# Second expert layer: every expert's rows by one-hot products on chip instead of gathers

## The chip, the cores and the metric

The kernel runs on the eight cores of one Trainium2 chip, one program for all of them. Each core works on its own 256 tokens (queries) of one of two sequences of 1024 tokens. The metric is the device time of the slowest core in microseconds.

A core has TensorE (PE, matrix products into PSUM banks), VectorE (DVE), ScalarE (ACT), GpSimd (POOL) and SyncE (SP, which mostly issues DMAs). Each works through its own queue in order, and they wait for each other at semaphores.

## The reference

A block of three layers, each added to its input: half of an expert layer, attention, and half of the same expert layer again. Layer norms stand ahead of each.

```python
x = x + 0.5 * _L0_ffn_ref(_layernorm(x), gate_up_proj, down_proj, router_w)
x = x + _L0_attn_ref(_layernorm(x), w_qkv, w_out, b_out)
x = x + 0.5 * _L0_ffn_ref(_layernorm(x), gate_up_proj, down_proj, router_w)
```

The expert layer has 8 experts of hidden size 352 on rows of 512. For each token the two largest of 8 router probabilities are kept and normalised to a sum of one; every chosen expert computes `silu(gate) * up @ down` and the results are added with these weights. All in float32.

## The kernel before

Work in float32 precision is done as three products of split operands: each operand has a high part (written by ScalarE as a copy in the format fp32r) and a low part (the rest, subtracted by VectorE), and high by high, high by low and low by high are added in PSUM.

The first expert layer (`m == 0`) runs on all 1024 tokens of a sequence, the second (`m == 1`) on the core's own 256. Only the second is touched here, and only how the rows of an expert come to TensorE.

**Routing of the second layer.** The normalised rows of the 256 tokens lie on chip as two tiles of 128 (`h_tile(1, t)`), and SyncE also stores them to the DRAM tensor `h_rows`. `dispatch(1)` on TensorE and `route(1)` on VectorE compute the logits, each token's two experts, and its place among the tokens of each expert (`place`, a number that is 4096 or more where the expert was not chosen). For each expert VectorE writes a mark of rows (`mark_rows`, into `at_row`), TensorE multiplies it with the token numbers (`table`), and VectorE makes from that the two lists (`list_rows`): `token_row`, which row of `h_rows` each place takes, and `result_row`, where its result goes in `y_rows`.

**A front** brings the 128 places of an expert as columns into PSUM bank 0 (`ROWS_BANK`). For experts 1 to 7 it is: GpSimd gathers the listed rows from `h_rows` into one of three buffers of `rows` by an indirect DMA, and TensorE's `front` transposes them in 4 instructions. Expert 0 has no gather. VectorE's `in_first` holds, for each of the 256 tokens, a 1 at its place (equal to `iota`) and 0 elsewhere, and `front_by_products` multiplies the two tiles of normalised rows with it: 4 chunks by 2 tiles, 8 full-precision products (each shows as two records in a profile). In either case ScalarE then copies the high part (`rowsT_hi`) and VectorE subtracts the low part (`rowsT_lo`).

**The order of an iteration.** `run_blocks` goes over the experts; in iteration `i` each engine's queue holds, in this order (`start` and `finish` of each engine):

- TensorE: front of expert i+1, gate half of i (`gate`, 12 products), transposes of the activations of i-1 (`back_acts`), up half of i (`up`), the table of expert i+4 while there is one, results of i-1 (`back_y`, 9 products). In iteration 0 the front of expert 1 stands between the gate half and the up half.
- ScalarE: high part of front i+1, first two quarters of the high part of the gate and up weights of i+1, sigmoid product of gate i, high part of the activations of i-1, other two quarters, high part of the down weights of i, copy of the results of i-1.
- VectorE: low part of front i+1, low part of the second quarter of the weights, mark of rows i+4, low part of the activations of i-1, low parts of the third and fourth quarter, product of expert i, list of i+4, low part of the down weights of i.
- GpSimd: gather of expert i+3, low part of the first quarter of the weights of i+1 (`lower`), scatter of the results of i-1. The first three gathers stand ahead of the loop.
- SyncE: loads of weights for later experts.

The last two experts' results stay on chip and are added through products with `is_kept`, marks that VectorE writes after the loop. A sweep behind the loop serves experts with over 128 tokens on a core; its own gathers are not touched.

The class `Blocks` decides which buffer each expert's rows take: `rows_slot` is a number of a buffer, or `None` for an expert whose front is by products.

Of the kernel before, what the change touches and what calls it, by code (L numbers as in the profile page):

```python
# [28 lines left out]
ALU = mybir.AluOpType  # L29
# [7 lines left out]
P = 128  # L37
# [5 lines left out]
FAR = 4096.0  # L43
SHORT = 32

IDENT, IOTA, ROW, TILE_ROW, SLOT_ROW, PICK, CONSTS = 0, 128, 256, 257, 265, 273, 281


class Blocks:
# [8 lines left out]
    def __init__(self, experts, tiles):  # L58
        self.plain, self.sweep = [], []
        self.slot, self.bank, self.rows_slot = {}, {}, {}  # L60
        for m, kb in enumerate(tiles):
            plain = [(m, e, k) for e in range(experts) for k in ((2, 0, 1) if m == 0 else (0,))]
            sweep = [(m, e, k) for e in range(experts) for k in range(2 if m == 0 else 1, kb)]
            for i, b in enumerate(plain):
                self.slot[b], self.bank[b], self.rows_slot[b] = i % 2 if m else b[2], i % 2, i % 3
            if m:

                self.rows_slot[plain[0]] = None
            self.plain.append(plain)
            self.sweep.append(sweep)  # L70
# [43 lines left out]
def macaron_block(nc, x, w_gu, w_dn, w_router, w_attn, b_out, consts, key_blocks, h_rows, y_rows, out):  # L114
# [139 lines left out]
    with ExitStack() as ctx:  # L254
# [38 lines left out]
        with ExitStack() as moe:  # L293
# [26 lines left out]
            gu_raw += [h_more[:].rearrange("p t d -> p (t d)"), x_sb[:, QT:TT, :].rearrange("p t d -> p (t d)")[:, 0:GU_COLS]]  # L320
            in_first, *is_kept = (h_more[:, n, 0:QT * P].rearrange("p (t r) -> p t r", r=P) for n in range(1 + KEPT))
            logits = sb(moe, "logits", [P, TT, NE])
# [34 lines left out]
            not_far = sb(moe, "not_far", [P, 1])  # L357
            first_place = sb(moe, "first_place", [P, QT, 1])
            token_row = sb(moe, "token_row", [P, NE, KBMAX], U32)
# [422 lines left out]
        def _(pool):  # L782
            def gather(b):
                m, e, k = b
                rows_of_block = SHORT if blocks.short(b) else P

                pool.wait_ge(lists_ready, m * NE + e + 1)
                if blocks.rows_free[b]:
                    pool.wait_ge(rows_full, blocks.n[blocks.rows_free[b]])
# [423 lines left out]
        def _(dve):  # L1213
# [63 lines left out]
            def route(m):  # L1277
# [32 lines left out]
                if m:  # L1310
                    v.tensor_copy(first_place[:], place[:, ts, 0:1])
                v.tensor_scalar(block_bits[:, ts, :], place[:, ts, :], P.bit_length() - 1, None, ALU.logical_shift_right)
                link(v.tensor_scalar(row_bits[:, ts, :], place[:, ts, :], P - 1, None, ALU.bitwise_and))
                if m:

                    v.tensor_tensor(in_first, first_place[:].to_broadcast([P, QT, P]), iota.unsqueeze(1).to_broadcast([P, QT, P]),
                                    ALU.is_equal).then_inc(first_marked, 1)
                v.tensor_copy(in_row[:, ts, :], row_bits[:, ts, :])
# [3 lines left out]
                if m:  # L1322
                    place_rows(m, slice(1, NE))
                link(v.tensor_copy(counts_f[:], totals))
                link(v.tensor_tensor(is_past[:, :, 0:KB], const[:, SLOT_ROW:SLOT_ROW + KB].unsqueeze(1).to_broadcast([P, NE, KB]),
# [15 lines left out]
                if m == 0:  # L1341
                    split_gu(0)

            def place_rows(m, es):
# [155 lines left out]
            def start(i, before):  # L1500
# [16 lines left out]
                for e in table_at(1, i):  # L1517
                    list_rows(1, e)

                if i == 3:  # L1520
# [305 lines left out]
        def _(pe):  # L1826
# [92 lines left out]

            def front(b):  # L1920
                slot, many = blocks.rows_slot[b], SHORT if blocks.short(b) else P
                wait_rows_in(pe, b)
# [9 lines left out]
            def front_by_products(b):  # L1932

                pe.wait_ge(first_marked, 1)
                pe.wait_ge(rows_lo, blocks.n[b] - 1)
                for c in range(KC):
                    for t in range(QT):
                        mm = pe.matmul(ps[:, ROWS_BANK, c * P:(c + 1) * P], h_tile(1, t)[:, c * P:(c + 1) * P], in_first[:, t, :],
                                       start=t == 0, stop=t == QT - 1)
# [421 lines left out]
```

## Time and profile before

| | |
|---|---|
| median of 3 runs | 473.91 us (470.53 to 474.78) |
| the profiled execution | 473.04 us, of which span of its slowest core 471.2 us |
| spans of the eight cores | 464.4 to 471.2 us |
| busy share of the span | TensorE 88%, VectorE 71%, ScalarE 48%, GpSimd 26% |
| the second layer's loop on the slowest core | gate half of expert 0 at 392.58 us, last transposes at 457.65 us |

The profile is of one execution on its slowest core. Times in rows are microseconds from the start of the span. A row of a time order merges instructions of one kind that follow each other; its busy time can reach past the start of the next row, since the end of an instruction overlaps the next one.

### The profile page before, as it was taken

Reading aid. Unit: us, or ns where it says so; the run is one execution under the profiler, and the core shown is the slowest. Engines: PE = TensorE matmul, PEld = TensorE weight load, DVE = VectorE, ACT = ScalarE, POOL = GpSimd, SP = SyncE. Lnnn points to the kernel's source line nnn. Section 1 sums busy time; section 2 is a strip of 40 time slices with the busy share of each in tenths; the row PEclk is TensorE's granted clock in tenths of the full one; section 3 lists DMA queues with packets and bytes.
Section 4 is the critical chain, followed back from the end, with each engine's and each line's share of the span. In section 5 each row is a group of like instructions: output and inputs, shape, how many; then the busy total and the mean of one; then the engine's idle time right before and its main releaser. Section 6 shows DMA issues by size and latency. Waiting matters only on the chain.

```text
span 471.2 us, 8087 instructions; the slowest of 8 cores (464.4 to 471.2 us)
## 1 busy us (share of the span) xinstructions
PE 412.5 (88%) x2955; PEld 327.0 (69%) x2955; DVE 333.8 (71%) x744; ACT 225.1 (48%) x366; POOL 121.6 (26%) x130
## 2 busy tenths in 40 slices
PE   3788999999998899999976798998798976989885
PEld 3487998898897696778754555655454766878862
DVE  3885856665572758898274295797978764899977
ACT  1815364565553545254324145355466234785850
POOL 0014225334345010000010043232435302363400
PEclk9988999999999989999999799999979988998999
DMA  7975265775676244717436332125520616689532
GB/s 201 340 210 161 92 181 169 251 235 161 193 245 198 105 143 133 225 45 123 95 96 175 87 68 58 40 52 158 197 83 14 220 59 183 142 251 307 151 114 99
DMA packets 23157, 71.39 MB, mean 151 GB/s; under 512 B 4887, under 2 KB 7447, under 8 KB 20546
## 3 DMA queue, kind: packets, MB, share of 16 engines
q1 hardware_dynamic: 18898, 59.11, 43.1%
q0 software_dynamic: 4208, 11.63, 8.4%
q8 instruction: 28, 0.46, 0.4%
q14 instruction: 23, 0.19, 0.1%
HBM read 53.91 MB, written 9.44 MB: 134 GB/s over the span
## 4 chain that ended last, share of the span: by engine, by line
PE 48%; DVE 25%; SPq 9%; issue 7%; DMA 5%; ACT 4%; another core or an unknown queue 1%; POOL 0%; DVEq 0%; ACTq 0%; POOLq 0%
PE ps L1832 22%; PE ps L1997 7%; DVE gu_lo L1231 5%; PE ps L2202 4%; SPq L589 4%; SPq L743 4%; PE ps L2174 3%; PE ps L1928 3%; PE ps L2214 2%; PE ps L1849 2%; DVE block_max L1681 2%; DMA rows<-h_rows,token_row 2%; DMA x_sb<-x 1%; DMA pair<-y_rows 1%; PE ps L2279 1%
## 5 line engine op out<-in xcount | busy, mean ns | idle before, releaser
L1231 DVE TENSOR_TENSOR gu_lo<-gu_raw,gu_hi 128x704 fp32r<-128x704 f32 (+1 forms) x63 | 56.2, 918 | 23.9 <-ACT gu_hi L920 15.9
L791 POOL DMA_INDIRECT rows<-h_rows,token_row x31 | 34.9, 1127 | 102.4 <-DVE result_row L1371 94.0
L1681 DVE TENSOR_REDUCE block_max<-ps 128x4 f32<-128x512 f32 x64 | 42.0, 686 | 20.4 <-PE ps L2174 19.9
L920 ACT ACTIVATE gu_hi<-gu_raw 128x704 fp32r<-128x704 f32 (+1 forms) x68 | 49.7, 756 | 11.8 <-PE ps L2279 9.3
L1193 ACT ACTIVATE pair<-ps 128x1024 f32<-128x1024 f32 x32 | 32.7, 1022 | 30.9 <-PE ps L2214 30.8
L901 POOL TENSOR_TENSOR x_sb<-x_sb,block_weight 128x256 f32<-128x256 f32 x27 | 20.3, 750 | 89.0 <-DVE block_weight L1724 88.5
L1832 PE MATMUL ps<-rowsT_hi,gu_hi 128*128 128x288 f32 (+1 forms) x192 | 35.2, 305 | 3.4 <-issue 2.9
L2174 PE MATMUL ps<-kst,qst 96*128 96x512 f32 x64 | 28.8, 475 | 9.5 <-DMA kst<-kT_hi 5.7
L801 POOL DMA_INDIRECT y_rows<-y_sb,result_row x20 | 21.8, 1089 | 57.2 <-ACT y_sb L1014 48.8
L1849 PE MATMUL ps<-const 128*128 128x128 f32 x194 | 29.9, 318 | 7.4 <-DVE counts L1641 7.4
L1997 PE MATMUL ps<-dn_hi,actsT 128*128 128x512 f32 (+3 forms) x102 | 35.8, 408 | 0.0
L1832 PE MATMUL ps<-rowsT_hi,gu_lo 128*128 128x288 f32 (+1 forms) x192 | 34.2, 299 | 0.6 <-issue 0.6
L1849 PEld LDWEIGHTS ps<-const 128*128 128x128 f32 x194 | 28.3, 230 | 7.7 <-DVE counts L1641 7.4
L1832 PE MATMUL ps<-rowsT_lo,gu_hi 128*128 128x288 f32 (+1 forms) x192 | 33.5, 297 | 0.0
L1014 ACT ACTIVATE y_sb<-ps 128x512 f32<-128x512 f32 (+1 forms) x29 | 15.1, 520 | 34.5 <-PE ps L1832 14.8
L1832 PEld LDWEIGHTS ps<-rowsT_hi,gu_hi 128*128 128x128 f32 (+1 forms) x192 | 28.1, 183 | 4.4 <-issue 3.5
L1250 DVE TENSOR_TENSOR dn_lo<-dn_raw,dn_hi 128x768 fp32r<-128x768 f32 x32 | 29.8, 951 | 0.0
L1832 PEld LDWEIGHTS ps<-rowsT_hi,gu_lo 128*128 128x128 f32 (+1 forms) x192 | 28.3, 182 | 1.1 <-issue 1.0
L1832 PEld LDWEIGHTS ps<-rowsT_lo,gu_hi 128*128 128x128 f32 (+1 forms) x192 | 27.9, 182 | 0.5 <-issue 0.5
L2174 PEld LDWEIGHTS ps<-kst,qst 96*128 96x128 f32 x64 | 12.3, 195 | 23.1 <-DVE block_max L1681 10.8
L1450 DVE TENSOR_TENSOR acts<-silu,ps 128x288 f32<-128x288 f32 (+1 forms) x24 | 10.9, 452 | 24.2 <-PE ps L1832 11.8
L929 ACT ACTIVATE dn_hi<-dn_raw 128x768 fp32r<-128x768 f32 x32 | 25.2, 837 | 2.7 <-DMA dn_raw<-w_dn 2.7
(210 smaller groups left out, 913.0 us busy)
## 6 DMA issues: line engine op xcount, KB each, us to landing
gu_raw<-w_gu SPq DMA_DIRECT2D x14, 1408.0 KB
dn_raw<-w_dn SPq DMA_DIRECT2D x16, 768.0 KB, 7.5
pair<-y_rows SPq DMA_DIRECT2D x10, 512.0 KB, 5.2
kst<-kT_hi SPq DMA_DIRECT2D x62, 64.0 KB, 2.0
gu_raw<-w_attn SPq DMA_DIRECT2D x3, 1024.0 KB
x_sb<-w_gu SPq DMA_DIRECT2D x2, 1408.0 KB, 9.1
x_sb<-x SPq DMA_DIRECT2D x4, 512.0 KB, 7.7
kst<-kT_lo SPq DMA_DIRECT2D x31, 64.0 KB, 2.0
```

The lines of the kernel that those rows point to most:

```text
L791: nc.gpsimd.indirect_dma_start(out=rows[0:rows_of_block, slot, :], out_offset=None, in_=h_rows, in_offset=bass.IndirectOffsetOnAxis(ap=tok ...
L801: nc.gpsimd.indirect_dma_start(out=y_rows, out_offset=bass.IndirectOffsetOnAxis(ap=result_row[:, e, k:k + 1], axis=0), in_=y_sb[:, slot, : ...
L920: nc.scalar.activation(gu_hi[:, j % 2, cols], gu_raw[place][:, cols], ACT.Copy).then_inc(gu_hi_done, 1)
L929: nc.scalar.activation(dn_hi[:, j % 2, cols], dn_raw[:, j % 2, cols], ACT.Copy).then_inc(dn_hi_done, 1)
L1193: nc.scalar.activation(probsT[:, step % 2, :, :].rearrange("p h q -> p (h q)"), ps[:, banks, :].rearrange("p b q -> p (b q)"), ACT.Exp, sc ...
L1231: v.tensor_tensor(gu_lo[:, j % 2, cols], gu_raw[raw_place(j)[0]][:, cols], gu_hi[:, j % 2, cols].bitcast(F32), ALU.subtract).then_inc(gu_l ...
L1250: v.tensor_tensor(dn_lo[:, j % 2, cols], dn_raw[:, j % 2, cols], dn_hi[:, j % 2, cols].bitcast(F32), ALU.subtract).then_inc(dn_lo_done, 1)
L1681: v.tensor_reduce(block_max[:, q, half * HALF_BLOCKS:(half + 1) * HALF_BLOCKS, h], bank.rearrange("p (j k) -> p j k", k=P), AX.X, ALU.max) ...
L1832: mm = pe.matmul(to, lhs(c, a), rhs(c, b), start=n == 0, stop=n == len(parts) - 1)
L1849: pe.matmul(ps[:, bank, 0:P], ident, ident, start=True, stop=True)
L1997: mm = pe.matmul(ps[0:SHORT if k == 2 else P, Y_BANKS[k], :], wide_acts(actsT_lo if a else actsT_hi, c)[:, PLACE[k]], (dn_lo if b else dn_ ...
L2174: mm = pe.matmul(bank, qst[0:STACK, g * HG + h, q * P:(q + 1) * P], kst[0:STACK, g % 2, h, half * BANK:(half + 1) * BANK], start=True, sto ...
```

## The change

The constant `BY_PRODUCTS = 8` makes all eight experts of the second layer take their rows by products. Their `rows_slot` becomes `None`. GpSimd's `gather` still waits for the expert's list and then returns without a DMA. TensorE's `front` turns to `front_by_products`. The marks lie in two places (`in_mark`, the first two of four slices of `h_more`) that experts use in turn. A new function `mark_first(e)` on VectorE writes them: for experts 0 and 1 in `route`, for expert i+2 at the end of VectorE's `start` in iteration i. Tables and lists stay.

```diff
@@ class Blocks
             if m:
 
-                self.rows_slot[plain[0]] = None
+                for b in plain[0:BY_PRODUCTS]:
+                    self.rows_slot[b] = None
@@ buffers
-            in_first, *is_kept = (h_more[:, n, 0:QT * P].rearrange("p (t r) -> p t r", r=P) for n in range(1 + KEPT))
+            marks = [h_more[:, n, 0:QT * P].rearrange("p (t r) -> p t r", r=P) for n in range(2 + KEPT)]
+            in_mark, is_kept = marks[0:2], marks[2:]
-            first_place = sb(moe, "first_place", [P, QT, 1])
+            first_place = sb(moe, "first_place", [P, QT, NE])
@@ GpSimd, gather
                 pool.wait_ge(lists_ready, m * NE + e + 1)
+                if blocks.rows_slot[b] is None:
+                    return
@@ VectorE, route
                 if m:
-                    v.tensor_copy(first_place[:], place[:, ts, 0:1])
+                    v.tensor_copy(first_place[:], place[:, ts, :])
...
                 if m:
 
-                    v.tensor_tensor(in_first, first_place[:].to_broadcast([P, QT, P]), iota.unsqueeze(1).to_broadcast([P, QT, P]),
-                                    ALU.is_equal).then_inc(first_marked, 1)
+                    mark_first(0)
...
                 if m:
                     place_rows(m, slice(1, NE))
+                    mark_first(1)
@@ VectorE
+            def mark_first(e):
+
+                if e >= 2:
+
+                    dve.wait_ge(rows_full, blocks.n[1, e - 2, 0])
+                v.tensor_tensor(in_mark[e % 2], first_place[:, :, e:e + 1].to_broadcast([P, QT, P]),
+                                iota.unsqueeze(1).to_broadcast([P, QT, P]), ALU.is_equal).then_inc(first_marked, 1)
@@ VectorE, start of an iteration
                 for e in table_at(1, i):
                     list_rows(1, e)
+                if i + 2 < BY_PRODUCTS:
+                    mark_first(i + 2)
@@ TensorE
             def front(b):
+                if blocks.rows_slot[b] is None:
+                    front_by_products(b)
+                    return
...
             def front_by_products(b):
 
-                pe.wait_ge(first_marked, 1)
+                pe.wait_ge(first_marked, b[1] + 1)
                 pe.wait_ge(rows_lo, blocks.n[b] - 1)
                 for c in range(KC):
                     for t in range(QT):
-                        mm = pe.matmul(ps[:, ROWS_BANK, c * P:(c + 1) * P], h_tile(1, t)[:, c * P:(c + 1) * P], in_first[:, t, :],
+                        mm = pe.matmul(ps[:, ROWS_BANK, c * P:(c + 1) * P], h_tile(1, t)[:, c * P:(c + 1) * P], in_mark[b[1] % 2][:, t, :],
                                        start=t == 0, stop=t == QT - 1)
```

TensorE's queue in iteration 2 of the second layer, from the table of expert 5 to the table of expert 6; `L1928` is the transposing `front`, `L1832` with `gu` names the gate and up halves, with `dn` the results, `L2035` the transposes of activations. Before:

```order
L1916 MATMUL ps<-token,at_row 128x2 x4
L1832 MATMUL ps<-dn_hi,actsT 128x512 x3
L1832 MATMUL ps<-dn_lo,actsT 128x512 x3
L1832 MATMUL ps<-dn_hi,actsT 128x512 x3
L1928 MATMUL ps<-const,rows 128x128 x4
L1832 MATMUL ps<-gu_hi,rowsT_hi 128x352 x4
L1832 MATMUL ps<-gu_lo,rowsT_hi 128x352 x4
L1832 MATMUL ps<-gu_hi,rowsT_lo 128x352 x4
L2035 MATMUL ps<-const,acts 128x128 x3
```

The same place of the changed kernel, whose lines have other numbers; `L1956` is `front_by_products`:

```order
L1931 MATMUL ps<-token,at_row 128x2 x4
L1847 MATMUL ps<-dn_hi,actsT 128x512 x3
L1847 MATMUL ps<-dn_lo,actsT 128x512 x3
L1847 MATMUL ps<-dn_hi,actsT 128x512 x3
L1956 MATMUL ps<-h_more,h_sb 128x128 x8
L1847 MATMUL ps<-gu_hi,rowsT_hi 128x352 x4
L1847 MATMUL ps<-gu_lo,rowsT_hi 128x352 x4
L1847 MATMUL ps<-gu_hi,rowsT_lo 128x352 x4
L2053 MATMUL ps<-const,acts 128x128 x3
```

Four transposes of gathered rows have become eight products with the marks; nothing else moved on TensorE.

VectorE's queue in iteration 1, from the low part of the activations (`actsT`) to the low part of the next front (`rowsT_lo`). Before:

```order
L1462 TENSOR_TENSOR actsT<-ps,actsT 128x384
L1231 TENSOR_TENSOR gu_lo<-gu_raw,gu_hi 128x704 x2
L1441 TENSOR_TENSOR acts<-silu,ps 128x352
L1368 TENSOR_SCALAR is_second<-ps 128x2
L1369 SCALAR_TENSOR_TENSOR token_row<-is_second,ps 128x2
L1371 SCALAR_TENSOR_TENSOR result_row<-is_past,ps 128x2
L1250 TENSOR_TENSOR dn_lo<-dn_raw,dn_hi 128x768 x2
L1432 TENSOR_TENSOR rowsT_lo<-ps,rowsT_hi 128x512
```

The same place of the changed kernel, where `h_more<-first_place` is the mark of expert i+2:

```order
L1475 TENSOR_TENSOR actsT<-ps,actsT 128x384
L1236 TENSOR_TENSOR gu_lo<-gu_raw,gu_hi 128x704 x2
L1454 TENSOR_TENSOR acts<-silu,ps 128x352
L1381 TENSOR_SCALAR is_second<-ps 128x2
L1382 SCALAR_TENSOR_TENSOR token_row<-is_second,ps 128x2
L1384 SCALAR_TENSOR_TENSOR result_row<-is_past,ps 128x2
L1354 TENSOR_TENSOR h_more<-first_place,const 128x256
L1255 TENSOR_TENSOR dn_lo<-dn_raw,dn_hi 128x768 x2
L1445 TENSOR_TENSOR rowsT_lo<-ps,rowsT_hi 128x512
```

One instruction came in, behind the list and ahead of the low parts of the down weights.

## Rows read from the trace of the kernel before

**Rows 1.** The page's first line.

```profile
span 471.2 us, 8087 instructions; the slowest of 8 cores (464.4 to 471.2 us)
```

**Rows 2.** Windows: length, busy (count) of PE, PEld, DVE, ACT, POOL; granted clock; DMA.

```profile
387.60:389.60 2.00, 1.97 (x21) 1.98 (x21) 1.57 (x11) 0.00 (x0) 0.00 (x0) 1.00 0.04 11
398.00:399.00 1.00, 1.00 (x6) 1.00 (x5) 0.00 (x0) 0.32 (x1) 0.00 (x0) 0.50 0.62 180
410.00:440.00 30.00, 27.47 (x158) 24.42 (x156) 29.02 (x46) 22.83 (x38) 16.16 (x11) 0.94 0.90 266
```

**Rows 3.** TensorE in time order: start, busy, what, [idle before it <- what ended it].

```profile
387.63 2.02 PE L1938 MATMUL ps<-h_more,h_sb 128*128 128x128 f32 x16 [0.19 <-issue]
389.49 0.24 PE L1916 MATMUL ps<-token,at_row 128*128 128x2 bf16 x4
...
397.52 1.12 PE L1928 MATMUL ps<-const,rows 128*128 128x128 f32 x4 [2.61 <-DMA rows<-h_rows,token_row]
...
401.32 0.25 PE L1916 MATMUL ps<-token,at_row 128*128 128x2 bf16 x4
...
449.10 0.96 PE L1832 MATMUL ps<-dn_hi,actsT 128*128 128x512 f32 x3 [0.90 <-DVE actsT L1462]
...
451.31 0.82 PE L1832 MATMUL ps<-gu_hi,rowsT_hi 128*128 128x352 f32 x4
```

**Rows 4.** TensorE in time order, iteration 2, in which it hardly waits.

```profile
409.69 0.60 PE L1928 MATMUL ps<-const,rows 128*128 128x128 f32 x4
410.05 0.88 PE L1832 MATMUL ps<-gu_hi,rowsT_hi 128*128 128x352 f32 x4
...
412.28 0.89 PE L1832 MATMUL ps<-gu_hi,rowsT_hi 128*128 128x352 f32 x4
...
414.30 0.25 PE L1916 MATMUL ps<-token,at_row 128*128 128x2 bf16 x4
414.41 0.94 PE L1832 MATMUL ps<-dn_hi,actsT 128*128 128x512 f32 x3
...
416.58 0.60 PE L1928 MATMUL ps<-const,rows 128*128 128x128 f32 x4
```

**Rows 5.** VectorE in time order.

```profile
387.11 0.42 DVE L1316 TENSOR_TENSOR h_more<-first_place,const 128x256 f32<-128x256 f32 x1
...
401.60 0.52 DVE L1441 TENSOR_TENSOR acts<-silu,ps 128x352 f32<-128x352 f32 x1 [1.59 <-PE ps L1832]
...
409.40 0.15 DVE L1368 TENSOR_SCALAR is_second<-ps 128x2 f32<-128x2 f32 x1
...
409.72 1.82 DVE L1250 TENSOR_TENSOR dn_lo<-dn_raw,dn_hi 128x768 fp32r<-128x768 f32 x2
...
437.92 2.81 DVE L1231 TENSOR_TENSOR gu_lo<-x_sb,gu_hi 128x704 fp32r<-128x704 f32 x1
...
444.89 0.68 DVE L1432 TENSOR_TENSOR rowsT_lo<-ps,rowsT_hi 128x512 fp32r<-128x512 f32 x1
446.11 2.47 DVE L1231 TENSOR_TENSOR gu_lo<-gu_raw,gu_hi 128x704 fp32r<-128x704 f32 x1 [0.54 <-ACT gu_hi L920]
448.50 0.55 DVE L1462 TENSOR_TENSOR actsT<-ps,actsT 128x384 fp32r<-128x384 f32 x1
448.97 1.68 DVE L1231 TENSOR_TENSOR gu_lo<-gu_raw,gu_hi 128x704 fp32r<-128x704 f32 x2
450.57 0.51 DVE L1441 TENSOR_TENSOR acts<-silu,ps 128x352 f32<-128x352 f32 x1
```

**Rows 6.** ScalarE in time order: the high parts of the fronts of experts 0 and 7.

```profile
389.69 0.60 ACT L974 ACTIVATE rowsT_hi<-ps 128x512 fp32r<-128x512 f32 x1 [8.47 <-PE ps L1938]
...
444.13 0.59 ACT L974 ACTIVATE rowsT_hi<-ps 128x512 fp32r<-128x512 f32 x1
```

**Rows 7.** GpSimd in time order: its quarter of the weight splits in iterations 5 and 6.

```profile
438.24 1.73 POOL L872 TENSOR_TENSOR gu_lo<-x_sb,gu_hi 128x704 fp32r<-128x704 f32 x1
...
446.05 1.77 POOL L872 TENSOR_TENSOR gu_lo<-gu_raw,gu_hi 128x704 fp32r<-128x704 f32 x1
```

More of the change, by code:

```diff
@@ L44 @@
 SHORT = 32
+BY_PRODUCTS = 8
 IDENT, IOTA, ROW, TILE_ROW, SLOT_ROW, PICK, CONSTS = 0, 128, 256, 257, 265, 273, 281
```

## The prediction

> **What bounds the kernel now.** I read the page first, then TensorE's order of time over the second expert layer, then VectorE, ScalarE and GpSimd over the same stretch, then short windows for clock and busy shares. The execution that I sum against spans 471.2 us on its slowest core [rows 1]; its whole time is 473.04 us, so 1.84 us lie around the span, and it stands 0.87 us below the median of the runs shown, 473.91 us.
>
> Everything that the edit touches runs between the second layer's routing and the last expert, about 387 to 458 us. Two engines are nearly full there: from 410 to 440 us VectorE is busy for 29.02 us of 30 and TensorE for 27.47 [rows 2]. So neither has much room for added work. In TensorE's rows [rows 3] the reader is to see one large hole: 2.61 us ahead of the transposes at 397.52 us, ended by the gather of expert 1's rows. Right behind it the granted clock is 0.50, which is 1.2 GHz [rows 2]. The holes of later experts are shorter and end on VectorE, as the 0.90 us ahead of 449.10 us do.
>
> **What goes.** Seven gathers leave GpSimd's queue, with expert 1's 2.61 us. Their tables and lists stay, since scatters and weights use them. So do GpSimd's waits for the lists; these cost nothing, since a list is finished an iteration before GpSimd reaches its wait.
>
> **What comes on TensorE.** Each of seven fronts was 4 transposes; it becomes the block that expert 0 already has. That block, 16 records for 8 full-precision products, begins at 387.63 us and its successor at 389.49 us [rows 3], so it occupies 1.86 us at a granted clock of 1.00 [rows 2]. The transposes occupy 0.36 us (409.69 to 410.05, [rows 4]). That is 1.50 us more each, 10.5 us for seven.
>
> **What comes on VectorE.** Seven marks of 128x256, each like the one at 387.11 us: 0.42 us, after which TensorE's block begins 0.52 us behind the mark's start [rows 3, 5]. Expert 1's mark falls into VectorE's wait for the first front and costs nothing. (Were that cover gone, it would cost 0.34.) The other six stand at the end of an iteration, behind the product and the list, ahead of the down-weight splits. The one copy that becomes 8 times wider still has 16 elements in a row; I take nothing for it.
>
> **The new wait.** Before, front i+1 waited for a gather that had long landed, except at expert 1. Now it waits for mark i+1, which VectorE writes only after product i-1. Behind the waiting front stand both half products of expert i; behind the front stand ScalarE's high part, VectorE's low part and the splits of weights i+1. So there is a circle: mark, front, ScalarE, VectorE's iteration, next mark. I walk it with rows.
>
> *From expert 0 to front 2.* Front 1 can start where the hole began, 397.52 - 2.61 = 394.91, and ends at 396.77. Its high and low parts pass ScalarE and VectorE while the up half runs. Up half and table take 2.13 (412.28 to 414.41, [rows 4]): 398.90. VectorE's product starts 0.28 behind the table's start (401.32 to 401.60, [rows 3, 5]), so 0.17 behind its end (the table takes 0.11, 414.30 to 414.41): 399.07. It takes 0.43 (0.51 listed, the next starting 0.08 before that end), the list 0.32 (409.40 to 409.72), and 0.52 after that front 2 starts: 400.34. It ends, and gate 1 starts, at 402.20. Before, gate 1 came behind table and transposes: 401.32 + 0.11 + 0.36 = 401.79. So the 2.61 us, and the slow clock behind them, are already spent on two longer fronts and a mark: **+0.41 us**.
>
> *One iteration, front start to front start, without table.* Front to ScalarE's high part: 2.06 (387.63 to 389.69, [rows 3, 6]). High part to VectorE's low part of the activations: 4.37 (444.13 to 448.50, [rows 5, 6]); in this stands the first weight split with 2.47 instead of 0.88 (the two behind it list 1.68 together, the second starting 0.08 before the first's end), because GpSimd's own split runs against it from 446.05 us [rows 7]. Low part and two more splits 2.07 (448.50 to 450.57), product 0.43, mark to front 0.52. Sum **9.45 us**. With a table and a list (experts 1 to 3) 0.34 and 0.32 more: **10.11 us**. VectorE's down splits, 1.74 us, fit into the time that front and high part need.
>
> *TensorE's own sum* is 1.86 + 2.23 (gate and transposes, 410.05 to 412.28) + 2.13 + 2.17 (results, 414.41 to 416.58) = 8.39, less than the circle, so TensorE waits 1 to 2 us in each iteration.
>
> *Last link.* Front 7 to gate 7: 2.06 + 4.37 + 2.81 (448.50 to 451.31) = 9.24. From front 2 to gate 7: 3 x 10.11 + 2 x 9.45 + 9.24 = 58.47 us, so gate 7 begins at 458.81 us instead of 451.31: **+7.5 us** with the +0.41 in it. From gate 7 to the end nothing of the edit is left. Sum: 471.2 + 7.5 + 1.84 = 480.5; counted from the median it would be 481.4. I say 481.0.
>
> **Bounds of what is not in the trace.** A mark inside the loop: nothing if the front waits on TensorE anyway, at most 0.52 each. The loss to GpSimd's split: 1.59 each (2.47 less 0.88), or nothing where they miss each other; I take it whole, as 446.05 and 438.24 us show it when GpSimd starts right behind ScalarE's first split, which is where it starts once its gathers are gone. Floor: from front 1 to gate 7 TensorE without any wait needs 7 fronts (1.86), 6 gates with transposes (2.23), 7 up halves (2.02, 412.28 to 414.30) with 4 tables (0.11) and 6 results (2.17): 13.0 + 13.4 + 14.6 + 13.0 = 54.0 us from 394.91, so gate 7 at 448.9 where the trace has 451.31. So no timing of these instructions gains more than 2.4 us, 0.5%.
>
> **Rivals.**
>
> *The clock falls in the loop (22%).* TensorE now idles twice an iteration, and ran at 1.2 GHz after the 2.61 us hole. But it stayed fast after the 0.90 us at 449.10. A fall over one front doubles it, +1.86; two falls give +3.7, a time near **484.5**.
>
> *VectorE's backlog swallows part of the front (12%).* At 444.89 us VectorE began its low part only 0.17 us after ScalarE had finished (444.13 + 0.59); it had its down split to do. If it arrives about 0.6 us late on average, six fronts lose 3.6 less: **477**.
>
> *Not slower: the two splits miss each other (11%).* This is one mechanism, in VectorE's first weight split. If it doesn't stall, the circle shrinks by 1.59, to 8.52 with a table; without, TensorE's 8.28 binds. Six links make 3 x 8.52 + 3 x 8.28 = 50.4, gate 7 starts at 400.34 + 50.4 = 450.7, 0.6 us earlier than before: **472.5**. It decides from the point at which VectorE's split holds its ground when it starts first or together.
>
> The Trainium skill, "SBUF — State Buffer", section "Who interferes with whom", says just this: VectorE with two operands in SBUF and a reading GpSimd instruction share a port pair, and whichever issues first keeps it while the other blocks. By that rule a VectorE split that starts first would not stall. Our trace doesn't agree: at 437.92 us VectorE starts 0.32 ahead of GpSimd's 438.24 and still takes 2.81 us [rows 5, 7]. I go by the row.
>
> *As worked out (55%)*: 479 to 482.
>
> **Numbers.** About 1% (4.7 us) is what a measurement of this kernel can tell from no change. Faster by more is shut out by the floor but for chance: 0.02. Within 1% come the missed splits and most of the backlog case: 0.20. Slower: 0.78. The range leaves out the missed splits, and reaches from the backlog case to somewhat over two falls of the clock: 475 to 486.
>
> **What would show it.** Right: no idle ended by a gather in TensorE's rows; fronts 1 to 7 as blocks of 16 records, 1.9 us each; front 2 near 400.3 us and then spacings near 10.1, 10.1, 10.1, 9.5, 9.5; an idle of about 0.5 us ahead of each front that ends on VectorE's mark, and of about 1 us ahead of the results; VectorE's first split near 2.4 us in six iterations. Wrong: spacings near 8.4 (TensorE binds, the splits missed each other), fronts of 3.7 us (the clock), or the first split at 0.9 us.

## The result, and the profile after

The changed kernel takes 481.64 us (median of 13 runs) against 473.67 for the kernel before on the same chip: a ratio of **1.0135**, 95% interval 1.0105 to 1.0165. A second measurement of the same pair (below) gave 1.0107 (1.0064 to 1.0150). So it is slower by some 5 to 6.4 us. (Four of the 13 executions of the changed kernel and one of the kernel before were disturbed, 485 to 510 us, and enter the medians but not the ratios; without them the changed kernel's median is 479.69.)

The page's first line answers to [rows 1], the window to the third row of [rows 2]:

```profile
span 480.2 us, 8252 instructions; the slowest of 8 cores (471.1 to 480.2 us)
410.00:440.00 30.00, 27.61 (x174) 23.85 (x173) 25.98 (x52) 20.09 (x33) 9.09 (x6) 1.00 0.63 230
```

VectorE, which was busy for 29.02 of these 30 us, now has 4 us free; TensorE waits for 2.4 us of 30, and its clock is full. The spans of single cores scatter by up to 9 us, mostly since earlier parts of the program let the loop begin up to 9 us apart on them. So the stage is read by itself: from the moment at which TensorE could begin front 1 (its start, less the wait ahead of it) to the last transposes of activations.

```
mean over the 8 cores, us                loop of the second layer   from there to the end
kernel before, two profiles              61.55, 61.12               14.15, 13.73
changed kernel, two profiles             66.56, 66.49               14.94, 15.79
```

The loop carries 5.0 to 5.4 us of the loss. In the changed kernel it is alike on all cores (66.4 to 67.1); before it ran from 60.1 to 63.0 in the first profile and from 59.3 to 62.3 in the second, in good part by what the gather of expert 1 happened to cost, and on some cores by a fall of TensorE's clock (below).

TensorE in time order, core 6, the seven fronts and the last link, answering to [rows 3, 4]:

```profile
399.06 2.03 PE L1956 MATMUL ps<-h_more,h_sb 128*128 128x128 f32 x16
404.36 2.05 PE L1956 MATMUL ps<-h_more,h_sb 128*128 128x128 f32 x16 [1.26 <-DVE h_more L1354]
413.92 2.05 PE L1956 MATMUL ps<-h_more,h_sb 128*128 128x128 f32 x16 [0.36 <-DVE h_more L1354]
423.43 2.05 PE L1956 MATMUL ps<-h_more,h_sb 128*128 128x128 f32 x16 [0.34 <-DVE h_more L1354]
432.95 2.05 PE L1956 MATMUL ps<-h_more,h_sb 128*128 128x128 f32 x16 [0.33 <-DVE h_more L1354]
439.46 0.96 PE L1847 MATMUL ps<-dn_hi,actsT 128*128 128x512 f32 x3 [0.29 <-DVE actsT L1475]
441.82 2.05 PE L1956 MATMUL ps<-h_more,h_sb 128*128 128x128 f32 x16
450.62 2.05 PE L1956 MATMUL ps<-h_more,h_sb 128*128 128x128 f32 x16
452.43 0.91 PE L1847 MATMUL ps<-gu_hi,rowsT_hi 128*128 128x352 f32 x4
459.25 0.82 PE L1847 MATMUL ps<-gu_hi,rowsT_hi 128*128 128x352 f32 x4
```

No wait on a gather is left. Fronts 2 to 5 wait for VectorE's mark. Starts are 5.30, 9.56, 9.51, 9.52, 8.87 and 8.80 us apart, and gate 7 follows 8.63 behind front 7. The chain that ended last runs right through the circle of the prediction (start, length, what):

```profile
413.53 0.35 DVE h_more L1354
413.87 0.04 issue
413.92 2.07 PE ps L1956 x16
416.00 0.02 ACT rowsT_hi L979
416.03 0.47 issue
416.50 1.48 ACT gu_hi L925 x2
417.97 0.02 issue
418.00 1.89 DVE gu_lo L1236
```

VectorE over this link, answering to [rows 5]; GpSimd's two records there follow, answering to [rows 7]:

```profile
416.63 0.69 DVE L1445 TENSOR_TENSOR rowsT_lo<-ps,rowsT_hi 128x512 fp32r<-128x512 f32 x1 [1.04 <-ACT rowsT_hi L979]
418.00 1.89 DVE L1236 TENSOR_TENSOR gu_lo<-x_sb,gu_hi 128x704 fp32r<-128x704 f32 x1 [0.67 <-ACT gu_hi L925]
419.81 0.41 DVE L1373 TENSOR_TENSOR at_row<-in_row,const 128x256 bf16<-128x256 f32 x1
420.14 0.54 DVE L1475 TENSOR_TENSOR actsT<-ps,actsT 128x384 fp32r<-128x384 f32 x1
```

```profile
415.03 1.51 POOL L806 DMA_INDIRECT y_rows<-y_sb,result_row  x1 [5.41 <-ACT y_sb L1019]
417.44 1.70 POOL L877 TENSOR_TENSOR gu_lo<-x_sb,gu_hi 128x704 fp32r<-128x704 f32 x1 [0.90 <-ACT gu_hi L925]
```

The first split takes 1.89 us, not the 2.47 that the prediction put there (1.83 to 1.93 in the six iterations). GpSimd's split ends at 417.44 + 1.70 = 419.14, VectorE's at 419.89, 0.75 behind it. In the kernel before it is the same: 446.05 + 1.77 = 447.82 and 446.11 + 2.47 = 448.58, 0.76 behind [rows 5, 7]. A split alone takes 0.88, so it is as if VectorE got 0.13 us in and then stood until GpSimd had finished; e4 and e8 below test this. What differs is when GpSimd finishes: 1.71 us behind VectorE's start there, 1.14 here. In the kernel before, both splits of [rows 7] come straight out of a scatter:

```profile
436.85 1.38 POOL L801 DMA_INDIRECT y_rows<-y_sb,result_row  x1 [3.24 <-ACT y_sb L1014]
...
445.04 1.02 POOL L801 DMA_INDIRECT y_rows<-y_sb,result_row  x1 [5.06 <-ACT y_sb L1014]
```

In the changed kernel the scatter is over at 416.54, and the split starts as soon as ScalarE's first quarter is written.

### The profile page after: what moved, and what is told of

The parts are those of the page before. It is cut to its first block, busy times and chain, and to the rows that moved or that the text cites. A ratio compares the mean times of both kernels' runs of the same rounds, so it can differ in the third digit from the quotient of the medians.

```text
span 480.2 us, 8252 instructions; the slowest of 8 cores (471.1 to 480.2 us)
## 1 busy us (share of the span) xinstructions
PE 421.7 (88%) x3039; PEld 335.2 (70%) x3039; DVE 332.8 (69%) x751; ACT 225.4 (47%) x366; POOL 112.6 (23%) x123
## 4 chain that ended last, share of the span: by engine, by line
PE 52%; DVE 26%; SPq 6%; issue 6%; ACT 5%; DMA 3%; POOL 0%; DVEq 0%; ACTq 0%; POOLq 0%
PE ps L1847 23%; PE ps L2015 8%; DVE gu_lo L1236 5%; PE ps L2220 4%; PE ps L2192 3%; PE ps L1956 3%; SPq L592 3%; DVE block_max L1696 3%; SPq L746 2%; ACT gu_hi L925 2%; PE ps L2232 2%; PE ps L1946 2%; DMA x_sb<-x 1%; DVE stats L1262 1%; DVE x_sb L1599 1%
## 5 line engine op out<-in xcount | busy, mean ns | idle before, releaser
L796 POOL DMA_INDIRECT rows<-h_rows,token_row x24 | 27.1, 1128 | 81.1 <-DVE result_row L1384 73.4
L1864 PE MATMUL ps<-const 128*128 128x128 f32 x194 | 28.3, 306 | 6.8 <-DVE counts L1656 6.8
L1864 PEld LDWEIGHTS ps<-const 128*128 128x128 f32 x194 | 26.8, 219 | 7.1 <-DVE counts L1656 6.8
L979 ACT ACTIVATE rowsT_hi<-ps 128x512 fp32r<-128x512 f32 (+1 forms) x32 | 16.2, 507 | 22.2 <-PE ps L1956 19.7
```

The source lines that it names most:

```text
L796: nc.gpsimd.indirect_dma_start(out=rows[0:rows_of_block, slot, :], out_offset=None, in_=h_rows, in_offset=bass.IndirectOffsetOnAxis(ap=tok ...
L1864: pe.matmul(ps[:, bank, 0:P], ident, ident, start=True, stop=True)
```

## The experiments

Ratios are to the kernel before, on the chip of the run. "Loop" and "last stretch" are the two means of above, from one profile each.

```
run                                            ratio (95%)               loop   last stretch
changed kernel                                 1.0135 (1.0105, 1.0165)   66.56  14.94
e1  products for experts 0 and 1 alone         0.9977 (0.9956, 0.9998)   59.82  13.92
e2  marks at the start of the iteration        1.0146 (1.0084, 1.0207)   63.78  15.59
e3  fronts with one tile of two                1.0070 (1.0038, 1.0102)   61.96  16.20
e4  first split whole on VectorE               1.0025 (0.9998, 1.0051)   62.19  14.44
e8  GpSimd's split later                       1.0149 (1.0091, 1.0207)   67.81  15.03
e5  before, first split whole on VectorE       0.9974 (0.9939, 1.0009)   59.46  14.79
e6  e1 and e4 together                         0.9906 (0.9874, 0.9938)   56.83  13.97
e10 e6 once more                               0.9885 (0.9842, 0.9927)   57.91  14.29
e7  e2 and e4 together                         0.9973 (0.9941, 1.0004)   60.10  14.45
e9  e7 with products for three experts         0.9930 (0.9903, 0.9958)   57.08  15.61
e11 changed kernel once more                   1.0107 (1.0064, 1.0150)   66.49  15.79
e12 kernel before once more (one run)          -                         61.12  13.73
```

**e1: products for two experts alone.**

```diff
-BY_PRODUCTS = 8
+BY_PRODUCTS = 2
```

> Only experts 0 and 1 take their rows by products (BY_PRODUCTS = 2); experts 2 to 7 are gathered and transposed as before, with no mark inside the loop. Theory (the hole of expert 1 was worth its 2.61 us and the slow clock behind it; what costs are the long fronts and marks inside the loop): front 1 is ready at once, one front is 1.5 us longer, gate 1 starts 1.5 to 2 us earlier than in the kernel before, and the loop's spacings stay those of before; time 0.995 to 0.997 of before, about 471.8 us. Rival (the hole only moves on, to the gather of expert 2, which is issued 1 to 2 us after list 2): an idle of 2 us or more, ended by a gather, ahead of front 2, and the time of before, 1.000.

Ratio 0.9977. The spacings are those of the kernel before again, and expert 1's hole is gone, but expert 2's gather is now late instead (TensorE, core 4, the worst; on the others front 2 comes 4.9 to 6.4 us behind front 1):

```profile
397.91 2.03 PE L1956 MATMUL ps<-h_more,h_sb 128*128 128x128 f32 x16
405.22 1.12 PE L1946 MATMUL ps<-const,rows 128*128 128x128 f32 x4 [3.26 <-DMA rows<-h_rows,token_row]
```

The expectation and its rival each hold in part: the time is near 0.997, and on three of the eight cores the wait moved on to expert 2 with over 2 us. So the loss of the changed kernel lies in the fronts of experts 2 to 7, and product front 1 alone shortens the loop by 1.3 to 1.7 us.

**e2: the marks earlier.** Each mark stands behind VectorE's low part of the front before, instead of at the end of the iteration.

```diff
                     front(b)
+                if i + 2 < BY_PRODUCTS:
+                    mark_first(i + 2)
                 gu, _ = splits_at(i) if i < len(plain) else (None, None)
...
                 for e in table_at(1, i):
                     list_rows(1, e)
-                if i + 2 < BY_PRODUCTS:
-                    mark_first(i + 2)
```

> The changed kernel with the mark of expert i+2 written at the start of iteration i, right behind the low part of front i+1, where VectorE was seen to idle 0.67 us for ScalarE. Theory (a circle of mark, front, ScalarE, VectorE's splits, next mark sets the loop): the 1.26 us ahead of front 2 and the 0.34 us ahead of fronts 3 to 5 vanish, spacings fall from 9.53 to 9.2 in the first three iterations and stay 8.8 in the last ones; 2.3 us faster than the changed kernel, ratio to before near 1.009. Rival (TensorE's added work alone sets the loop, the waits for marks being its slack): no idle goes without another coming, spacings stay 9.5, ratio stays 1.013.

The waits for the mark go, the loop is 2.8 us shorter, and spacings are 9.0, 9.0, 9.0, 8.9 and 8.7, not TensorE's 8.36: TensorE now waits inside the iteration, on VectorE's table mark and activations. The whole time (1.0146, a wide interval) doesn't show the gain: the last stretch of this profile is 0.65 longer, and the interval, 5.8 us wide, reaches down to a gain of 2.4 us on the changed kernel. A part of the gain may be lost outside the loop; that stays open.

```profile
417.24 1.95 PE L1956 MATMUL ps<-h_more,h_sb 128*128 128x128 f32 x16
423.58 0.25 PE L1931 MATMUL ps<-token,at_row 128*128 128x2 bf16 x4 [0.24 <-DVE at_row L1373]
424.05 0.96 PE L1847 MATMUL ps<-dn_hi,actsT 128*128 128x512 f32 x3 [0.21 <-DVE actsT L1475]
426.25 1.95 PE L1956 MATMUL ps<-h_more,h_sb 128*128 128x128 f32 x16
```

**e3: half a front.** Experts 1 to 7 multiply the first tile alone, so rows of the second 128 tokens are missing.

```diff
-                    for t in range(QT):
+                    for t in range(QT if b[1] == 0 else 1):
...
-                                       start=t == 0, stop=t == QT - 1)
+                                       start=t == 0, stop=b[1] > 0 or t == QT - 1)
```

> The changed kernel with the fronts of experts 1 to 7 made of one tile's products instead of two (8 records instead of 16); the rows of the second 128 tokens are left out of the computation. Theory (the front stands on the circle with its full length): each spacing shrinks by 0.9 us, 9.53 to 8.6 and 8.8 to 7.9, the sum of the loop by about 6 us; ratio near 1.000. Rival (VectorE's backlog of down splits hides part of the front): spacings shrink by less than half of that, under 3 us in all, ratio 1.007 or more.

A front lists 1.16 us instead of 2.05, and the spacing with a table falls from 9.53 to 8.64: by 0.89, the whole of it. So the front is a link of the circle there and not hidden behind it. The wait for the mark stays:

```profile
418.29 1.16 PE L1956 MATMUL ps<-h_more,h_sb 128*128 128x128 f32 x8 [0.33 <-DVE h_more L1354]
426.93 1.16 PE L1956 MATMUL ps<-h_more,h_sb 128*128 128x128 f32 x8 [0.33 <-DVE h_more L1354]
```

The time was expected near 1.000 and is 1.0070, the number that the rival named, though not by its mechanism. Halving front 1 gains nothing, since front 2 then waits 2.10 us for its mark instead of 1.26; one of the spacings without a table falls by 0.5 alone; so the loop is 4.6 us shorter, not 6. And the last stretch of this profile is 1.3 us longer.

**e4: the first weight split whole on VectorE.** GpSimd's quarter for experts 2 to 7 goes to VectorE.

```diff
-            shared = max(0, j - GU_BASE[1])
+            shared = 0
...
-                    if m and 0 < i < NE - 1:
-                        lower(GU_BASE[1] + i + 1, GU_COLS, 0, gu_first_done)
...
-            lower(GU_BASE[1] + 1, GU_COLS, 0, gu_first_done)
...
-                if GU_BASE[1] < j:
-
-                    chunks = range(max(chunks.start, 1), chunks.stop)
```

> The changed kernel with the first quarter of each expert's gate and up weights split by VectorE instead of GpSimd. Theory (GpSimd's split holds VectorE's next split up by about 1 us, on the circle, while VectorE idles 0.67 us just ahead of it): VectorE does the first quarter in that idle time in 0.8 us and the second runs in 0.88 instead of 1.83 to 1.93 us; the circle falls below TensorE's own sum, spacings go to 8.3 to 8.4 us, 4.9 us faster than the changed kernel; ratio near 1.003. Rival 1 (TensorE's work alone sets the loop): spacings unchanged at 9.5 and 8.8, ratio 1.013. Rival 2 (VectorE is the bound by its sum of work): 0.8 us more in each of six iterations, 4.8 us slower than the changed kernel, ratio 1.023.

VectorE has 0.88 us more to do in each of six iterations, and the kernel is 1.1% faster than the changed one. Two splits take 1.70 together and begin at once, in the time in which VectorE waited 0.67 for ScalarE's second quarter:

```profile
414.58 0.69 DVE L1439 TENSOR_TENSOR rowsT_lo<-ps,rowsT_hi 128x512 fp32r<-128x512 f32 x1 [1.04 <-ACT rowsT_hi L976]
415.26 1.70 DVE L1230 TENSOR_TENSOR gu_lo<-x_sb,gu_hi 128x704 fp32r<-128x704 f32 x2
416.87 0.42 DVE L1367 TENSOR_TENSOR at_row<-in_row,const 128x256 bf16<-128x256 f32 x1
```

From the low part's start to the table mark's it takes 2.29 us instead of 3.18, and the spacing goes from 9.53 to 8.65, by the same 0.89 (0.3 short of the 8.3 to 8.4 expected; e7 gets there). Two fronts of core 6:

```profile
411.86 2.05 PE L1950 MATMUL ps<-h_more,h_sb 128*128 128x128 f32 x16 [0.15 <-DVE h_more L1348]
420.51 2.05 PE L1950 MATMUL ps<-h_more,h_sb 128*128 128x128 f32 x16
```

**e8: GpSimd's split later.** It waits for ScalarE's second quarter, as VectorE's first does.

```diff
-                pool.wait_ge(gu_hi_done, j * GU_CHUNKS + c + 1)
+                pool.wait_ge(gu_hi_done, j * GU_CHUNKS + c + 2)
```

> The changed kernel, with GpSimd's part of each weight split of experts 2 to 7 held back until ScalarE has finished the second quarter instead of the first, so about 0.5 to 0.7 us later. Theory (the term of the prediction that was too large is VectorE's first weight split, because GpSimd's split began 0.2 us behind ScalarE's first quarter and not 0.7): with GpSimd later, the first split lists 2.3 to 2.5 us again instead of 1.85, spacings of the fronts rise from 9.54 to about 10.1 with a table and from 8.87 to about 9.4 without, and the kernel takes 2.5 to 3.5 us more than the changed one, a ratio of 1.019 to 1.021 to the kernel before. Rival (VectorE's split costs what it costs, whenever GpSimd begins): spacings and time as in the changed kernel, ratio 1.0135. Rival (the splits miss each other when GpSimd is later): first split about 0.9, spacings 8.6, ratio near 1.003.

The first split is free of the stall, as the third expectation had it (0.89), but the spacings are not the 8.6 that went with it: the stall goes to VectorE's next instruction with two operands in SBUF. VectorE on core 6 with a table, and in an iteration without; then GpSimd:

```profile
415.79 0.89 DVE L1236 TENSOR_TENSOR gu_lo<-x_sb,gu_hi 128x704 fp32r<-128x704 f32 x1 [0.67 <-ACT gu_hi L925]
416.60 1.94 DVE L1373 TENSOR_TENSOR at_row<-in_row,const 128x256 bf16<-128x256 f32 x1
...
436.74 0.56 DVE L1475 TENSOR_TENSOR actsT<-ps,actsT 128x384 fp32r<-128x384 f32 x1
437.42 2.50 DVE L1236 TENSOR_TENSOR gu_lo<-gu_raw,gu_hi 128x704 fp32r<-128x704 f32 x2
```

```profile
415.92 2.35 POOL L877 TENSOR_TENSOR gu_lo<-x_sb,gu_hi 128x704 fp32r<-128x704 f32 x1 [1.58 <-ACT gu_hi L925]
...
436.01 2.36 POOL L877 TENSOR_TENSOR gu_lo<-gu_raw,gu_hi 128x704 fp32r<-128x704 f32 x1 [2.15 <-ACT gu_hi L925]
```

VectorE starts 0.13 us ahead and keeps its 0.89; GpSimd takes 2.35 instead of 1.70. Then the table mark stands until GpSimd ends at 418.27 and ends 0.27 later; the low part of the activations, which reads PSUM, runs beside GpSimd's split in its usual time; the splits behind it take 1.68 + 0.82, since GpSimd ends 0.95 behind their start (0.95 less 0.13). Spacings are 10.04 with a table, near the 10.11 of the prediction, and 8.92 without. The loop is 1.25 us longer, not 2.5 to 3.5.

**e5: the kernel before with the split on VectorE**, the same edit as e4, made to the kernel before.

> The kernel before, with the whole first weight split of experts 2 to 7 on VectorE and none of it on GpSimd, nothing else. Tells what the overlap of the two splits cost the kernel before, where the gathers stand. Theory (the stall of VectorE's split stands in the circle only where VectorE ends the wait: the spacings of before of 9 us and more): these fall by 1 to 1.6 us each to about 7.0 to 7.8, the ones of 6.9 (TensorE's own sum) stay, and the kernel takes 3 to 5 us less than the kernel before, ratio 0.989 to 0.994. Rival (the kernel before hides the stall, it matters only with marks in the circle): ratio 0.998 to 1.001.

The loop is 2.1 us shorter and the time 0.26%, not distinguishable from none: the expectation of 3 to 5 us was wrong. The longest spacing falls from 9.3 to 7.1, but the next one rises from 7.4 to 8.2 and more, and the last stays near 8: TensorE is met by the next waits, VectorE's activations and a late gather, that of expert 7 on core 6 (below), that of expert 6 on cores 1, 3 and 7:

```profile
426.22 0.96 PE L1826 MATMUL ps<-dn_hi,actsT 128*128 128x512 f32 x3 [1.20 <-DVE actsT L1456]
436.69 0.66 PE L1922 MATMUL ps<-const,rows 128*128 128x128 f32 x4 [1.41 <-DMA rows<-h_rows,token_row]
```

That less of the gain is seen in the time than in the loop has a cause outside it: the last stretch is longer by the late landing that is told under e11 and e12.

**e6 and e10: two product fronts, and the split on VectorE** (the edits of e1 and e4).

> The changed kernel with products for experts 0 and 1 alone (BY_PRODUCTS = 2; the others gather as before) and the whole first weight split of experts 2 to 7 on VectorE. A candidate that beats both. Theory (two costs apart from each other: expert 1's gather, 1 to 2.5 us, which two products take away, and VectorE's stall against GpSimd's split, 3 to 5 us, which the other edit takes away): spacings 7.0 to 7.5, ratio 0.985 to 0.991 to the kernel before. Rival (both take away the same wait): ratio as with the better of the two alone, 0.992 to 0.997.

> The kernel with products for experts 0 and 1 and the whole first weight split on VectorE, once more beside the one with three products, to compare the two on one chip. Theory: ratio 0.987 to 0.993 as before, front 1 to front 2 5 to 7 us with a wait on the gather. Rival (its first measurement was low by chance): 0.994 or more.

Ratios 0.9906 and 0.9885, 468.9 and 469.4 us: the best here, ahead of both kernels. In the loop the two gains (1.7 of e1, 2.1 of e5, against before) add up to what both give, 3.6 and 4.7.

**e7: eight product fronts, early marks, and the split on VectorE** (the edits of e2 and e4).

> The changed kernel with both edits that shorten the circle: marks of experts 2 to 7 written at the start of VectorE's iteration, and the whole first weight split on VectorE. No link of the circle mark, front, ScalarE, VectorE is then late, and TensorE's own sum is what is left: 1.83 + 2.23 + 2.13 + 2.17 = 8.36 us with a table, 8.25 without. Theory: spacings of 8.3 to 8.5 with no wait ahead of the fronts, front 2 at 4.3 us behind front 1, time 5.5 to 7 us below the changed kernel's and within 1 us of the kernel before, ratio 0.998 to 1.002; so eight fronts by products can be no better than the gathers, since TensorE binds. Rival (another engine binds at 8.65 as with the split on VectorE alone): ratio 1.003 or more, waits on VectorE's low part or product.

Ratio 0.9973. Spacings of 8.37, 8.30, 8.28, 8.50 and 8.05 are TensorE's own sum, but for about 0.2 us in that of 8.50, in which its results wait for VectorE's activations; there is no wait ahead of fronts 3 to 7; in the window of 410 to 440 us TensorE is busy for 29.80 of 30:

```profile
410.00:440.00 30.00, 29.80 (x195) 27.60 (x193) 27.91 (x56) 22.96 (x38) 3.63 (x3) 1.00 0.68 227
```

So once the circle is untied eight product fronts cost no more than the gathers did before, nor, within the noise, more than gathers with the same split on VectorE (e5, 0.9974, with a loop 0.6 us shorter and a last stretch 0.3 us longer). But e6, with six gathers less their stalls, has a loop 2.2 to 3.3 us shorter.

**e9: as e7, products for three experts.**

> The run before this one with both edits of the circle (early marks, the whole first weight split on VectorE), but products for experts 0 to 2 alone (BY_PRODUCTS = 3). Tells whether a third front by products is worth its 1.5 us. Theory (in the kernel with two products the gather of expert 2 is still waited for, front 1 to front 2 takes 5.0 to 7.0 us there and 4.25 where front 2 is made by products): front 2 at 4.25 us behind front 1 on every core, the next spacing 8.4, then 7.0 to 7.2; from the moment at which front 1 can start to the last transposes 56 to 58 us, as with two products (56.8 in the mean), so ratio 0.988 to 0.993. Rival (the wait goes on to expert 3's gather): spacing front 2 to 3 of 9 us and more, ratio 0.993 to 0.998.

Front 2 comes 4.25 us behind front 1 on every core and the third product front costs about what it saves: a loop of 57.1 beside e10's 57.9 on the same chip. The time is yet 2.2 us above e10's, and the profile has 1.3 of it in the last stretch, 15.61 against 14.29: the block of kept results, of which e11 and e12 tell, lists over 5 us on six of e9's eight cores and on one of e10's.

**e11 and e12: both kernels once more**, for the 1.4 us that the loop doesn't carry.

> The changed kernel once more, for a second profile: from the moment at which front 1 can start to the last transposes 66.5 us on each core, as in the first (mean 66.56), 5.0 more than the kernel before. Open is the rest of the change, about 1.4 us, of which the mean over the cores of the stretch from the last transposes to the end of the span had 0.8 (14.94 against 14.15). Theory (that stretch differs between cores and executions of either kernel, and owes nothing to the edit): its mean falls anywhere from 13.9 to 15.5. Rival (the edit lengthens it): 14.9 or more again, with the kernel before at 14.2 or less again.

> The kernel before once more, for a second profile beside that of the changed one: the loop again 60 to 63 us by core (mean 61.5). Theory (the last stretch owes nothing to the edit): its mean over the cores anywhere from 13.9 to 15.5. Rival (the edit lengthens it by 0.8): 14.2 or less again, while the changed kernel has 14.9 or more.

The rival holds: the last stretch is longer in the changed kernel in both profiles, by 0.8 and 2.1 us. The first of two places is TensorE's last block, the eight products that add the kept results. They list 3.67 us, but 5.37 in six of the 16 core profiles of the changed kernel, against one of the 16 of before. Such a core of the changed kernel (core 3 of e11: TensorE's row, then windows ahead of the block, in it, and at its end):

```profile
464.16 5.37 PE L2311 MATMUL ps<-y_sb,h_more 128*128 128x512 f32 x8 [2.56 <-issue]
```

```profile
459.00:464.10 5.10, 2.37 (x9) 1.61 (x9) 4.75 (x28) 0.60 (x1) 0.00 (x0) 1.00 0.14 51
464.20:468.50 4.30, 4.30 (x6) 1.77 (x7) 1.92 (x3) 0.00 (x0) 0.00 (x0) 0.60 0.02 4
468.50:469.50 1.00, 1.00 (x3) 0.19 (x1) 0.72 (x2) 0.00 (x0) 0.00 (x0) 1.00 0.00 0
```

The granted clock is 0.60 in the mean of this block, so most of it ran at 1.2 GHz, behind 5.1 us in which TensorE was busy for 2.37. This explains some 0.5 us (5/16 of 1.7). The kernel before waits as long there on some cores (up to 2.98 us) and keeps its clock on all but one. Why the changed kernel loses it more often wasn't tried. Over all profiles here the block lists over 5 us on 5 of 48 cores in kernels with at most two product fronts and on 25 of 64 in those with three or more.

The second place is the very end. The last store of the output lands 2.4 to 3.2 us after its issue on the 16 cores of the changed kernel, and 2.0 to 2.1 on the 16 of before, 1.0 more in the mean. Issues and queues in the last us, core 0 of e11, then core 0 of e12:

```profile
q14 instruction: 1, 0.01, 0.4%
out<-x_sb SPq DMA_DIRECT2D x1, 256.0 KB, 3.2
...
out<-x_sb SPq DMA_DIRECT2D x1, 256.0 KB, 2.0
```

In the changed kernel one DMA packet of the kind `instruction` starts 1.8 us behind the store's issue on every core; in the kernel before none runs there. With the block's 0.5 us this makes up the 1.4. e2, e3, e5 and e8 have the packet at the same place and land after 2.4 to 3.2 us; in e1, e4, e6, e7, e9 and e10 there is none, or one that starts within 0.4 us of the issue, and the store lands after 2.0 to 2.4. e5 has the fronts of before, so product fronts are not needed for it; whether the packet holds the landing up wasn't tried.

## Why the prediction came out as it did

The time, 481.0 forecast and 481.64 measured, lies in the range, and the sign and the mechanism were right. But that it came out so close is luck. The sum had +7.5 us; by the ratios the loss is 6.4 and 5.1. In the sum the loop was 3.7 us too long, the core that it was counted against 1.2 us too slow, and the end, of which nothing was expected, cost 0.8 and 2.1 us; these errors mostly cancel. By its steps:

- **What goes.** Right: no wait on a gather is left, front 1 follows directly on the tables.
- **The front, 1.86 us.** Right: 1.81 from its start to the next block, 2.05 listed; e3 shows that it counts in full in the spacings with a table.
- **From expert 0 to front 2.** Forecast 5.43 from front 1 to front 2, measured 5.30.
- **The circle.** Right as a chain: the trace's own chain goes mark, front, ScalarE, VectorE's split, mark, and e2, e3, e4 and e8 each move one link. The waits ahead of the fronts were 0.34 instead of 0.5, and none ahead of fronts 6 and 7, where TensorE's results behind VectorE's activations come last.
- **The term that was too large: the first weight split "with 2.47 instead of 0.88".** It takes 1.83 to 1.93. Forecast spacings of 10.11, 9.45 and 9.24 became 9.53, 8.84 and 8.63, each 0.6 lower, six times. From front 1 to gate 7 the prediction has 5.43 + 58.47 = 63.90 us, the trace 60.19. The prediction took its rows for GpSimd starting "right behind ScalarE's first split"; there it came out of a scatter, later than that, and so held VectorE longer.
- **Against which core.** The 7.5 us were summed against core 0, whose loop of 62.74 is 1.2 above the mean of the eight. By the mean the loop lost 5.0. Core 0's fourth spacing is 10.59 where five cores have 9.3 to 9.4: after a wait of 1.35 us its results ran at a granted clock of 0.57 (424 to 427 us), where three products else list 0.86. The prediction's reading of the later holes left this out:

```profile
424.61 1.48 PE L1832 MATMUL ps<-dn_lo,actsT 128*128 128x512 f32 x3
```

- **"From gate 7 to the end nothing of the edit is left."** Wrong by 0.8 and 2.1 us in the two pairs of profiles, in the block of kept results and in the last store's landing.
- **The clock falls (22%).** Not in the loop: every front lists 2.05 and the window from 410 to 440 us has a clock of 1.00. It fell behind the loop, where the rival didn't look.
- **VectorE's backlog (12%).** No: VectorE waits for ScalarE's high part in nearly every iteration (1.04 at 416.63).
- **The splits miss each other (11%).** Not in the changed kernel. e4, which has no split on GpSimd there, gives the spacings that this rival named (8.65 and 8.2, against 8.52 and 8.28).

The Trainium skill, "SBUF — State Buffer", section "Who interferes with whom", has it that whichever of the two issues first keeps the shared pair, and that a VectorE instruction with at most one operand in SBUF doesn't contend, outside its modes that use two ports. The prediction set the rule aside for the row at 437.92 us. The runs agree with it: GpSimd 0.56 ahead, VectorE stands; VectorE 0.13 ahead (e8), GpSimd stands, and the activations that come from PSUM aren't touched. At 437.92 VectorE's split ended 0.76 us behind GpSimd's as well, though it was recorded as starting first. GpSimd had a scatter under way, until 438.23; whether that held the pair, or GpSimd's record starts late, stays open.

## What to carry to other kernels

A stall between two engines is priced by when the other one ends, so take both starts from the order of the new kernel, not a duration from the old one: here VectorE's instruction ended 0.75 us behind GpSimd's, whatever it had listed elsewhere. When a producer moves onto engines that also consume its result, walk the circle first: the same eight product fronts cost 1.1 to 1.4% with the mark at the end of the iteration and a shared split, and nothing that could be measured once both links were taken out (e7). Use the new way only where the old one waits: products for the first two experts and gathers for the rest, with the split on VectorE (e6, e10), are faster by about 1% than the kernel before and 2% than the changed one. Products for two experts alone (e1) gained 0.2%.

## What was not expected of the hardware

- Work taken off GpSimd and put on VectorE, the busier engine, made VectorE's part shorter: six splits of 0.88 added, 0.89 us gained in each spacing with a table, since the overlap had cost 1.01 and VectorE had 0.67 to wait.
- In e8 VectorE's start 0.13 us ahead of GpSimd's moved the stall from one instruction to a later one (a table mark of 1.94 instead of 0.41 us) and cost 0.5 us more in each such spacing, though the first split became 1.0 us shorter.
- The block of eight products behind the loop lost its clock (1.2 GHz for most of it, 1.7 us) on six of 16 core profiles of the changed kernel and one of 16 of before, after waits of like length. What decides it stays open.
- In the changed kernel a packet of the kind `instruction` starts 1.8 us behind the issue of the last store, and the store lands 1.0 us later in the mean than in the kernel before, which has no such packet there. e5, whose edit touches neither the fronts nor the store, shows the same.
